# Centred norms, and the order of scores, exponentials and outputs in the attentions, in the tail of a two-layer Perceiver block

**Profile.** How to read it: one execution, slowest core, us unless ns; L and a number is a source line. 1 busy time by engine, 2 the same in 40 slices (tenths; PEclk the granted TensorE clock), 3 DMA queues, 4 the chain that set the end, 5 groups by cost and what they waited for, 6 DMA issues and landing times.

```text
span 968.0 us, 24113 instructions
## 1 busy us (share of the span) xinstructions
PE 859.8 (89%) x10741; PEld 597.4 (62%) x10743; DVE 583.5 (60%) x1101; ACT 440.7 (46%) x605; POOL 267.5 (28%) x305
## 2 busy tenths in 40 slices
PE   8999999999999999999999777978997878878753
PEld 5577667767766776677677555646444667545542
DVE  4866766776677667667766734352785353343586
ACT  3566665566656666655665443322110122213343
POOL 4424533452354245335523411120001000020100
PEclk9999999999999999999999996776999678778855
DMA  7001011101100110011010000000000000000000
GB/s 319 2 36 36 3 36 36 36 2 36 36 20 18 36 36 2 35 36 37 2 36 1 2 1 2 1 2 2 1 0 1 1 1 1 1 1 1 2 1 22
DMA packets 4374, 21.25 MB, mean 22 GB/s; under 512 B 672, under 2 KB 1712, under 8 KB 4144
## 3 DMA queue, kind: packets, MB, share of 16 engines
q1 hardware_dynamic: 4272, 19.72, 5.5%
HBM read 19.19 MB, written 0.52 MB: 20 GB/s over the span
## 4 chain that ended last, share of the span: by engine, by line
PE 71%; DVE 14%; ACT 10%; issue 3%; POOL 1%; another core or an unknown queue 0%; DVEq 0%; ACTq 0%; POOLq 0%
PE PS L347 9%; PE PS L393 9%; PE PS L380 8%; PE PS L402 5%; PE PS L357 5%; PE PS L341 5%; PE PS L220 3%; ACT arena L432 3%; PE PS L672 3%; PE PS L375 2%; ACT arena L732 2%; PE PS L1011 2%; PE PS L324 2%; PE PS L661 2%; PE PS L862 2%
## 5 line engine op out<-in xcount | busy, mean ns | idle before, releaser
L470 DVE TENSOR_REDUCE mx<-PS 128x1 f32<-128x400 f32 (+1 forms) x480 | 252.1, 567 | 107.5 <-PE PS L357 103.6
L432 ACT ACTIVATE arena<-PS 128x2048 f32<-128x2048 f32 (+1 forms) x112 | 196.4, 1753 | 106.1 <-PE PS L380 106.1
L380 PE MATMUL PS<-Qz,kT 32*128 32x256 f32 (+1 forms) x1664 | 120.6, 375 | 0.0
L393 PE MATMUL PS<-arena 128*32 128x192 f32 (+3 forms) x3328 | 113.6, 276 | 0.1
L347 PE MATMUL PS<-early,arena 128*128 128x256 f32 (+1 forms) x416 | 112.6, 396 | 0.0
L393 PEld LDWEIGHTS PS<-arena 128*32 128x32 f32 (+1 forms) x3328 | 82.4, 109 | 41.0 <-issue 25.1
L263 POOL TENSOR_TENSOR rstd<-rstd,vecs 128x4 f32<-128x4 f32 x22 | 22.6, 1030 | 275.6 <-DVE rstd L250 275.6
L380 PEld LDWEIGHTS PS<-Qz,kT 32*128 32x128 f32 (+1 forms) x1664 | 95.8, 182 | 1.4
L357 PE MATMUL PS<-kTb,Qzb 32*128 32x400 bf16 (+1 forms) x480 | 89.8, 334 | 0.8 <-ACT arena L441 0.5
L347 PEld LDWEIGHTS PS<-early,arena 128*128 128x128 f32 (+1 forms) x416 | 69.5, 185 | 16.7 <-DVE mx L470 5.4
L357 PEld LDWEIGHTS PS<-kTb,Qzb 32*128 32x128 bf16 x480 | 32.1, 91 | 49.1 <-issue 27.3
(11 more groups left out here) (294 smaller groups left out, 1299.9 us busy)
## 6 DMA issues: line engine op xcount, KB each, us to landing
arena<-ctx_in SPq DMA_DIRECT2D x16, 768.0 KB
late<-late_in SPq DMA_DIRECT2D x1, 4941.0 KB, 17.7
early<-early_in SPq DMA_DIRECT2D x1, 960.0 KB, 4.8
arena<-ctx_in SPq DMA_DIRECT2D x16, 32.5 KB
out<-arena SPq DMA_DIRECT2D x2, 256.0 KB, 2.0
vecs<-vecs_in SPq DMA_DIRECT2D x1, 35.5 KB, 4.5
```

The source lines that it names most:

```text
L380: mm = pe.matmul(PS[0:r, g, (t % 2) * 256:(t % 2) * 256 + 256], kT[mpar][h, t * P:t * P + r], Qz[mpar][h, :, :], start=False, stop=True, s ...
L393: mm = pe.matmul(PV[32 * g:32 * g + 32, c0:c1], VK[mpar][0:r, t, 40 * g + w0:40 * g + w0 + 32], p[0:r, g, (t % 2) * 256 + c0:(t % 2) * 256 ...
L432: act.activation(PR[(mpar + i) % 2][0:r, :, 0:256 * len(ts)], PS[0:r, 0:4, 0:256 * len(ts)], ACT.Exp).then_inc(s["exp_done"], 1)
L470: dve.tensor_reduce(mx[:, g, pair, chunk:chunk + 1], J[:, 0:c.stop - c.start], AX_X, ALU.max)\
```

**Old kernel.**

| what | value |
| --- | --- |
| time, median of 3 runs | 971.41 us (970.11 to 976.74) |
| the profiled execution: its time, its span | 969.98 us, 968.0 us |
| busy in the span: PE, PEld, DVE, ACT, POOL | 859.8, 597.4, 583.5, 440.7, 267.5 us |
| chain that ended last, share of the span | PE 71%, DVE 14%, ACT 10%, issue 3%, POOL 1% |
| mean granted TensorE clock | 0.906 |
| 640 to 968 us: 620 to 660 / 740 to 780 / 900 to 940 us, PE busy | 31.64 / 27.95 / 26.32 of 40 us |
| granted clock in the same three stretches | 0.76 / 0.69 / 0.69 |
| L732, exponential over 128x2048, x12 | 22.5 us in all, 1876 ns each |
| L672, products with V, x512 from 620 us on | 19.6 us in all, 228 ns each |

**Task.**

```python
def _layernorm(x, axis=-1, eps=1e-05):
    m = jnp.mean(x, axis=axis, keepdims=True)
    v = jnp.var(x, axis=axis, keepdims=True)
    return (x - m) / jnp.sqrt(v + eps)

def reference(x, ctx_1024, ...):          # x (16, 64, 128), ctx (16, 1601, 128), float32
    ...
    def _L0_attn_ref(x, Wqkv, bqkv, Wout, bout):      # 16 heads of 8
        b, s, e = x.shape
        qkv = x @ Wqkv + bqkv
        qkv = qkv.reshape(b, s, H, 3 * HD)
        q, k, v = (qkv[..., :HD], qkv[..., HD:2 * HD], qkv[..., 2 * HD:])
        scores = jnp.einsum('bqhd,bkhd->bhqk', q, k) / jnp.sqrt(jnp.float32(HD))
        attn = jax.nn.softmax(scores, axis=-1)
        out = jnp.einsum('bhqk,bkhd->bqhd', attn, v).reshape(b, s, e)
        return out @ Wout + bout
    ...
    x = x + _L0_xattn_ref(_layernorm(x, axis=-1), ctx_1024, ...)   # cross-attention over 1601 context rows
    x = x + _L0_attn_ref(_layernorm(x, axis=-1), ...)              # attention 0
    x = x + _L0_ffn_ref(_layernorm(x, axis=-1), ...)               # attention 1 (with rotation of q and k), then experts
    x = x + _L1_xattn_ref(ctx_1024, _layernorm(x, axis=-1), ...)   # two linear attentions and a small FFN, each followed by a norm
    x = x + _L1_attn_ref(_layernorm(x, axis=-1), ...)              # attention 2, causal
    x = x + _L1_ffn_ref(_layernorm(x, axis=-1), ...)               # quantized FFN with a convolution
    return x
```

**Change tried.** Three things are changed in the tail. First, the norms with a mean (all but those of the experts and the very first one) multiply by a constant matrix `centre`, the identity less 1/128, so that TensorE's result in PSUM is already centred. ScalarE squares it from PSUM, VectorE copies it to SBUF once the square is done, and 1/std is spread into the bank of the variance. The first norm keeps its old form. Second, the preparation of q and k: ScalarE scales q into `QS` in SBUF; from it VectorE makes the four masked bf16 copies and GpSimd the four masked f32 copies, where VectorE and ScalarE made two f32 copies each and GpSimd cast them; the f32 keys are evicted by VectorE and no longer by ScalarE. Third, the f32 rounds: the second scores follow the first exponential, and no longer the first division; the second exponential is made in two pieces of two banks; the products with V of the rounds go to banks 0 and 1, the first behind the first piece and the second behind the second. The transposition then uses bank 2.

```diff
...
         xT = W["xT"]
+        centre = W["rswap"]
         ident_b = sb("ident_b", [P, P], BF16)
...
-        def mean_bank(f, c):
+        def cent_bank(f, c):
             return PS[:, 2 * f, :] if c == 0 else PS[:, 6, :] if (f, c) == (0, 1) else bk(f, 2)
...
             return PS[:, 2 * f + 1, :] if c == 0 else PS[:, 5, :] if (f, c) == (0, 1) else bk(f, 3)
+
+        def spread_bank(f, c):
+            return cent_bank(f, c) if c == 0 else var_bank(f, c)
...
                 pe.wait_ge(*ready)
-                pe.matmul(mean_bank(f, c), mean_w, src[:, fcols(f)], start=True, stop=True).then_inc(s[f"n_pe{f}"], 1)
+                pe.matmul(cent_bank(f, c), mean_w if c == 0 else centre, src[:, fcols(f)], start=True, stop=True)\
+                    .then_inc(s[f"n_pe{f}"], 1)
             yield 0
...
             for t in range(4):
-                mm = pe.matmul(mean_bank(f, c)[:, t * P:(t + 1) * P], rstd[:, 4 * f + t:4 * f + t + 1].to_broadcast([P, P]),
-                               ident, start=True, stop=True)
+                mm = pe.matmul(spread_bank(f, c)[:, t * P:(t + 1) * P],
+                               rstd[:, 4 * f + t:4 * f + t + 1].to_broadcast([P, P]), ident, start=True, stop=True)
             mm.then_inc(s[f"n_pe{f}"], 1)
...
         def norm_act(act, f, c, src, ready, dst=None, shift=None):
-            if c in (3, 4):
+            if c == 0:
+                act.wait_ge(*at("n_dve", f, c, "cent"))
+                x = CENT[:, fcols(f)]
+            elif c in (3, 4):
                 act.wait_ge(*ready)
-                x = src
+                x = src[:, fcols(f)]
             else:
-                act.wait_ge(*at("n_dve", f, c, "cent"))
-                x = CENT
-            act.activation(SQ[:, fcols(f)], x[:, fcols(f)], ACT.Square).then_inc(s[f"n_act{f}"], 1)
+                act.wait_ge(*at("n_pe", f, c, "mean"))
+                x = cent_bank(f, c)
+            act.activation(SQ[:, fcols(f)], x, ACT.Square).then_inc(s[f"n_act{f}"], 1)
             yield 0
...
         def norm_dve(dve, f, c, src, ready, dst, gain=None):
-            if c not in (3, 4):
+            if c == 0:
                 dve.wait_ge(*ready)
                 dve.wait_ge(*at("n_pe", f, c, "mean"))
-                dve.tensor_tensor(CENT[:, fcols(f)], src[:, fcols(f)], mean_bank(f, c), ALU.subtract).then_inc(s[f"n_dve{f}"], 1)
-                x, eps = CENT, 1e-5
+                dve.tensor_tensor(CENT[:, fcols(f)], src[:, fcols(f)], cent_bank(f, c), ALU.subtract).then_inc(s[f"n_dve{f}"], 1)
+            elif c not in (3, 4):
+                dve.wait_ge(*at("n_pe", f, c, "mean"))
+                dve.wait_ge(*at("n_act", f, c, "square"))
+                dve.tensor_copy(CENT[:, fcols(f)], cent_bank(f, c)).then_inc(s[f"n_dve{f}"], 1)
+            yield 0
+            dve.wait_ge(*at("n_pe", f, c, "var"))
+            dve.tensor_scalar(rstd[:, 4 * f:4 * f + 4], var_bank(f, c)[:, 0:4], 1e-6 if c in (3, 4) else 1e-5, None, ALU.add)\
+                .then_inc(s[f"n_dve{f}"], 1)
+            yield 0
+            dve.wait_ge(*at("n_pe", f, c, "spread"))
+            x = src[:, fcols(f)] if c in (3, 4) else CENT[:, fcols(f)]
+            if gain is None:
+                ins = dve.tensor_tensor(dst[:, fcols(f)], x, spread_bank(f, c), ALU.mult)
             else:
-                x, eps = src, 1e-6
-            yield 0
-            dve.wait_ge(*at("n_pe", f, c, "var"))
-            dve.tensor_scalar(rstd[:, 4 * f:4 * f + 4], var_bank(f, c)[:, 0:4], eps, None, ALU.add).then_inc(s[f"n_dve{f}"], 1)
-            yield 0
-            dve.wait_ge(*at("n_pe", f, c, "spread"))
-            if gain is None:
-                ins = dve.tensor_tensor(dst[:, fcols(f)], x[:, fcols(f)], mean_bank(f, c), ALU.mult)
-            else:
-                ins = dve.scalar_tensor_tensor(dst[:, fcols(f)], x[:, fcols(f)], gain, mean_bank(f, c), ALU.mult, ALU.mult)
+                ins = dve.scalar_tensor_tensor(dst[:, fcols(f)], x, gain, spread_bank(f, c), ALU.mult, ALU.mult)
             ins.then_inc(s[f"n_dve{f}"], 1)
...
             ROT.append([pr[0][:, HALF * i:HALF * (i + 1)] for i in range(4)])
+            QS.append(SQ[:, fcols(f)])
             NMa.append(place(P).bitcast(BF16).rearrange("p (i c) -> p i c", i=2))
...
                     pe.wait_ge(*at("a_act", f, c, "v"))
-                    pe.wait_ge(*at("a_act", f, c, "kb"))
-                    if c == 1:
-                        pe.wait_ge(*at("a_dve", f, c, "sin_k"))
-                    pe.wait_ge(*at("a_pool", f, c, "qzb0"))
+                    pe.wait_ge(*at("a_dve", f, c, "qzb" if c == 1 else "k"))
                 else:
...
                 for i in range(2):
-                    if r == 0 and i == 1:
-                        pe.wait_ge(*at("a_pool", f, c, "qzb1"))
                     for bb in range(4):
...
                     pe.wait_ge(*at("a_dve", f, c, "minus"))
+                    pe.wait_ge(*at("a_pool", f, c, "qz"))
                 else:
-                    pe.wait_ge(*at("a_dve", f, c, "z0"))
+                    pe.wait_ge(*at("a_act", f, c, "exp0"))
                 if masked:
...
                 yield 0
-                pe.wait_ge(*at("a_act", f, c, f"exp{r}"))
-                o = bk(f, 0)[:, 0:288].rearrange("p (a h n) -> p a h n", a=4, n=9)
+            for r in range(2):
+                pe.wait_ge(*at("a_act", f, c, f"exp{r + 1}"))
+                o = bk(f, r)[:, 0:288].rearrange("p (a h n) -> p a h n", a=4, n=9)
                 for pp in range(2):
...
             for k in range(4):
-                mm = pe.transpose(bk(f, 1)[:, k * P:(k + 1) * P], Z[f][:, k * P:(k + 1) * P], ident)
+                mm = pe.transpose(bk(f, 2)[:, k * P:(k + 1) * P], Z[f][:, k * P:(k + 1) * P], ident)
             mm.then_inc(s[f"a_pe{f}"], 1)
...
         def attn_act(act, f, c, bk_bias):
-            q = proj(f, c, 0).rearrange("p (b q) -> p b q", q=L)
             if c == 1:
                 yield 0
-                act.wait_ge(*at("a_pool", f, c, "q"))
-            else:
-                act.wait_ge(*at("a_dve", f, c, "qz"))
-            for j in (2, 3):
-                if c == 1:
-                    ins = act.activation(Qa[f][:, :, j, :], ROT[f][0].rearrange("p (b q) -> p b q", q=L), ACT.Copy,
-                                         scale=V["mask_j"][:, j:j + 1])
-                elif c == 0:
-                    ins = act.activation(Qa[f][:, :, j, :], q, ACT.Identity, scale=m8[:, j:j + 1], bias=bqm[:, j:j + 1])
-                else:
-                    ins = act.activation(Qa[f][:, :, j, :], q, ACT.Copy, scale=m8[:, j:j + 1])
-            ins.then_inc(s[f"a_act{f}"], 1)
-            if c == 1:
                 act.wait_ge(*at("a_pool", f, c, "k"))
...
             else:
+                act.wait_ge(*at("a_pe", f, c, "q"))
+                if c == 0:
+                    act.activation(QS[f], proj(f, c, 0), ACT.Identity, scale=R8, bias=bq8[:, :]).then_inc(s[f"a_act{f}"], 1)
+                else:
+                    act.activation(QS[f], proj(f, c, 0), ACT.Copy, scale=R8).then_inc(s[f"a_act{f}"], 1)
                 act.wait_ge(*at("a_pe", f, c, "k"))
-                for dst in (Ka[f], Kab[f]):
-                    if bk_bias is None:
-                        ins = act.activation(dst, proj(f, c, 1), ACT.Copy)
-                    else:
-                        ins = act.activation(dst, proj(f, c, 1), ACT.Identity, bias=bk_bias)
-                    ins.then_inc(s[f"a_act{f}"], 1)
+                if bk_bias is None:
+                    ins = act.activation(Kab[f], proj(f, c, 1), ACT.Copy)
+                else:
+                    ins = act.activation(Kab[f], proj(f, c, 1), ACT.Identity, bias=bk_bias)
+                ins.then_inc(s[f"a_act{f}"], 1)
             act.wait_ge(*at("a_pe", f, c, "v"))
...
             yield 0
-            for r in range(2):
-                act.wait_ge(*at("a_pe", f, c, f"score{r}"))
-                act.activation(PRB[f][r], PS[:, 4 * f:4 * f + 4, :], ACT.Exp).then_inc(s[f"a_act{f}"], 1)
+            act.wait_ge(*at("a_pe", f, c, "score0"))
+            act.activation(PRB[f][0], PS[:, 4 * f:4 * f + 4, :], ACT.Exp).then_inc(s[f"a_act{f}"], 1)
+            yield 0
+            act.wait_ge(*at("a_pe", f, c, "score1"))
+            for k in range(2):
+                g = slice(2 * k, 2 * k + 2)
+                act.activation(PRB[f][1][:, g, :], PS[:, 4 * f + 2 * k:4 * f + 2 * k + 2, :], ACT.Exp).then_inc(s[f"a_act{f}"], 1)
                 yield 0
-                yield 0
+            yield 0
             act.wait_ge(*at("a_pe", f, c, "turned"))
-            act.activation(ZT[f], bk(f, 1), ACT.Copy).then_inc(s[f"a_act{f}"], 1)
-            yield 0
-            yield 0
-
-        def attn_dve(dve, f, c):
-            ps_q = proj(f, c, 0).rearrange("p (b q) -> p b q", q=L)
+            act.activation(ZT[f], bk(f, 2), ACT.Copy).then_inc(s[f"a_act{f}"], 1)
+            yield 0
+            yield 0
+
```

(55 more changed lines are left out.)

**Outcome.** The kernel now needs 0.88% less time.

The changed kernel took 963.28 us (median of 6 runs, 960.8 to 967.17) against 971.96 us before (970.11 to 976.74): a ratio of 0.9912, 95% interval 0.9886 to 0.9938. That is 8.7 us less. It lies in the forecast range (948 to 968), 5 us above the forecast of 958 us, and on the side of "within 1%", to which the prediction gave 0.28.

A forecast was written before the change was run, and what follows sets the result against it. The prediction took the tail behind about 565 us as a chain mostly of TensorE, broken by waits for other engines. It summed 971.4 - 6 - 4 - 3.5 = 957.9, predicting 958 us, range 948 to 968 us.

The forecast's parts named there:

- The rounds: Tail's f32 attention rounds: half of 5.5 us of exponential waits, and the divisions no longer waited for, save 3.5 us.
- The norms: Sixteen tail norms lose VectorE's 0.69 us subtraction ahead of the square; TensorE waits in nine or ten: 6 us.
- a danger: VectorE's copy, waiting for the square, delays the other stream by 0.6 us per norm; with VectorE-GpSimd hold-ups, 974 us.
- The preparation: Tail's q and k preparation: about 2 us off each of four exposed cases of six, half taken back: 4 us.
- a collision of VectorE and GpSimd: In q and k preparation both work on one tile and may hold each other up; half the gain taken back.
- the sum: Predicted gains in the tail: 6 us for norms, 4 for q and k preparation, 3.5 for attention rounds.

The follow-up runs named there:

- the matrix later: The changed kernel with the line that makes the centring matrix moved behind VectorE's two weight sums; 961.68 us, ratio 0.9892 to the kernel before.
- the matrix alone: The kernel before with only the instruction that makes the centring matrix put in, its result used nowhere; 976.78 us against 970.86, ratio 1.0065.

**Why the prediction was right in direction and range, and 5 us too low.**

The main cause of the 8.7 us gained is the new order of the attention rounds, which in the last attention kept TensorE at the upper level of its clock. Put alone into the kernel before, the new order gave a ratio of 0.9925 (0.9898 to 0.9952), 7.3 us, or 4.8 by the medians; taken out of the changed kernel (with the line that makes the centring matrix moved), it cost 5.4 us by the ratios. The norms and the preparation together, without it, gave 5.1 us (0.9948, 0.9916 to 0.9979). In the profiles, each kernel with the new order took 51.0 to 52.6 us for the last attention, and each without it 56.4 to 57.5.

- **The rounds** were put down at 3.5 us: half of 5.5 us of waits for the exponential, and some divisions. This term was too small: by the ratios it measured 5.4 to 7.3 us. It priced waits alone, and they do not carry the gain. From 640 us on TensorE's waits for the exponential ahead of the products with V fell from 5.5 to 2.0 us, but the second scores, which now wait for the first exponential, took 2.0 us of new waits. The step that was left out is the clock. From the first f32 scores of the last attention to its last product with V, the kernel before took 34.7 us at a granted clock of 0.84, and the same with the new rounds alone 29.6 us at 0.96: of these 5.1 us only 1.1 were idle time, and 4.0 were busy time of the same 564 matmuls. With the old order the clock fell to 1.2 GHz twice in this stretch, for about 3.3 us each time, in all three kernels that have it; with the new order it did so in none of five. What in the old order makes it fall is not shown. In attentions 0 and 1 the new rounds gained nothing by themselves (111.9 us together with and without them), and beside the new norms and preparation 2.4 us (108.9 against 111.3). Attention 1 became shorter only where the new rounds and the new preparation came together: 53.7 us in two such kernels and 50.6 in the changed kernel, against 55.4 to 56.4 in each kernel that lacks either. Why it needs both is open, and so is why the changed kernel was 3.1 us below the other two there; its granted clock was 0.79 and theirs 0.75.
- **The norms** were put down at 6 us and measured 3.5, with overlapping intervals. The mechanism was right: with the centred result ready in PSUM, TensorE's wait for the square fell from 11.7 to 2.6 us in the last 328 us. The step that failed is to take a removed wait of TensorE as time gained. The wait for the power grew from 6.1 to 8.7 us, the one for VectorE's softmax in the linear attention from 3.7 to 7.6. In the linear attention one TensorE stretch that had waited 4.95 us for the square and then 2.18 us for the softmax waited 0.74 and 6.08 us afterwards: VectorE and ScalarE had the same work ahead of the softmax, and most of the gap only moved. The copy that waits for the square also stands ahead of the other stream on VectorE: this was named as a danger, and at the start of the tail it cost up to 1.5 us (the first projection came 30.9 to 31.5 us after the last key reduction in three kernels with the new norms, and 30.0 to 30.6 in three with the old ones).
- **The preparation** of q and k was put down at 4 us, already halved for a collision of VectorE and GpSimd, and measured 2.3 us, with overlapping intervals. That collision was small: one VectorE copy took 0.49 us in the median of 24, 1.49 at most. The larger price was on GpSimd's own queue: its four copies take 6.9 us in one piece, and the other stream's power of the norm stood behind them, 6.93 us of the chain in attention 1. TensorE waited 1.88 us for that power, against 0.55 us with the old preparation.
- **The line that makes the centring matrix** was not in the sum at all. It takes 0.28 us, but it delayed two VectorE copies past the start of GpSimd's 3.02 us multiplication and 2.05 us memset, and the copies then took 5.06 us in place of 0.28, with TensorE waiting 5.26 us. Moved behind two other VectorE instructions in the changed kernel, it let the tail start 3.5 us earlier, of which the whole time showed about 2 us by the ratios, with overlapping intervals, and 0.7 us between the two profiles. Put alone into the kernel before, it made the tail start 4.0 us later, and the kernel was slower by 0.65% (0.43 to 0.87%), 6.3 us; but in its profile 4.4 of 6.1 us lay ahead of the place that the line can change, and 1.7 behind it. So the delay at the start of the tail is shown, and a price of 6 us for the line is not. The Trainium skill says in "SBUF — State Buffer", section "Who interferes with whom", that VectorE's copies in a two-port mode and GpSimd's instructions take one shared pair of ports for a whole instruction, and that whichever issues first blocks the other. The trace agrees on the order: 0.28 us for the copies when they started 0.16 us ahead of GpSimd, 5.06 us when GpSimd started first. The hold lasted longer than GpSimd's first instruction: the copies ended 0.08 us behind the memsets that followed the 3.02 us multiplication.

By the stages, the tail became 13.9 us shorter from its first projection to its end, close to the 13.5 us of the sum, and started 4.9 us late. That closeness is luck in good part: two terms were too large and one too small, and the profile is that of the fastest of six executions; with the line moved the tail took 392.0 us, 11.1 us less than before. That kernel took 961.68 us (ratio 0.9892, 0.9851 to 0.9933), and its parts, taken out one at a time, add up to 5.4 + 3.5 + 2.3 = 11.2 us against 10.5 measured by the ratio. All four intervals overlap, so the shares stay open. Single profiles, counted from the key reduction to the end, give another split: 423.5 us with all three parts, 427.5 without the norms, 429.1 without the preparation, 427.1 without the rounds, and 426.7 with the rounds alone against 433.2 before. They agree that each part gains, and that the rounds alone reach well over half of the whole gain, but not on the order of the three when one is taken out.

In the experts the clock took some of the gain back. In the changed kernel TensorE enters the experts 3.2 us earlier than before, but its first matmuls there run at the lower of the two levels, 1.2 GHz: 3.76 us for four 128x512 products that took 1.96 us. The stretch to the next stage took 16.2 us at a mean granted clock of 0.80, where it had been 13.4 us at 1.00; in the stage behind it 1.9 us came back (51.7 us against 53.6). Every run in which the rounds came together with the new norms or the new preparation showed it (16.0 to 16.2 us); the rounds alone did not (13.5).

**What to carry to other kernels.**

In a stage that is mostly TensorE, look at the granted clock before and after, and not at the waits alone: here a new order of the same matmuls gave 1.1 us of idle time and 4.0 us of busy time. A new instruction between two engines that hold each other up is priced by what it makes change places, not by its length: look at what starts within a few tenths of a microsecond behind it, and put one-time constants into a gap where that engine waits anyway. A removed wait on TensorE is only worth what the next releaser, on VectorE or GpSimd, had in hand at that point; read the next wait of the same stage before adding the first one up. When work moves to an idle engine, look for the other stream's short instruction that stands behind it in that engine's queue.

**What the runs showed of the hardware.**

- GpSimd's masked copy of 128x512 f32 in SBUF took 1.56 us in the median of 24 and up to 2.32; the same masked copy on VectorE, written as bf16, took 0.49 us.
- VectorE's subtraction with both operands in SBUF (128x128) took 0.28 us with GpSimd idle and 1.95 us while GpSimd's multiplication ran; it ended 0.15 us behind that multiplication (544.61 us against 544.46), while GpSimd's memset, which reads nothing, was already running.
- The first 20 microseconds differ between profiles whose kernels begin alike. In three of the eight (the matrix later, the matrix alone, the new rounds alone) the first 20 matmuls took 6.8 to 7.3 us in place of 5.8 to 6.1, the granted clock from 14 to 20 us was 0.50 to 0.54 in place of 1.00, and the last key reduction began at 538.9 to 539.5 us in place of 534.6 to 534.9. For this reason stages are counted here from the last key reduction and not from the start of the span. The whole time of these profiled executions holds this difference, and it is larger than what the norms or the preparation measured by the ratios.
- Four mask products of 128x512 in bf16 took 1.91 us while the granted clock was at its lower level and 1.03 us at the upper one.
- Splitting the exponential over 128x2048 (1.88 us) into two of 128x1024 cost 1.02 us each, 0.16 us more in all.
